# Another order of the calls in all five engine programs of an attention and feed-forward block

## What was changed

The calls of the five programs (TensorE, ScalarE, VectorE, GpSimd, SyncE) stand in a new order, in the start, the loops and the end alike. No function is changed; the calls, their number, the buffers and the waits in them are the same. Lines of the loops, and some of the start:

```diff
@@ TensorE, start
             setup_first()
+            setup_attn()
+            setup_peak()
+            setup_row()
             setup_mod()
-            setup_attn()
-            setup_row()
-            setup_peak()
...
@@ TensorE, loop over b, u = 2 * b, gp = 8 * b
                 out_project(u - 2)
+                maxima(u + 1, 2)
                 down(u - 3, 0)
-                maxima(u + 1, 2)
                 transposes_d(u - 4)
+                scores(gp + 3, 0, 2)
                 transposes_a(b + 1)
-                scores(gp + 3, 0, 2)
                 down(u - 3, 1)
                 maxima(u + 1, 3)
                 transposes_b(u - 2)
                 keys(u - 4)
+                max_rows(u + 1)
                 scores(gp + 3, 2, 4)
-                max_rows(u + 1)
                 project(u + 2)
+                context(q)
+                scores(gp + 4, 0, 2)
+                context(q + 1)
+                scores(gp + 4, 2, 4)
+                scores(gp + 5, 0, 2)
                 receptance(u - 4)
-                scores(gp + 4, 0, 2)
-                context(q)
-                scores(gp + 4, 2, 4)
-                context(q + 1)
+                maxima(u + 2, 0)
                 up(u - 2, 0, 1)
-                maxima(u + 2, 0)
+                maxima(u + 2, 1)
                 up(u - 2, 1, 2)
-                maxima(u + 2, 1)
-                scores(gp + 5, 0, 2)
+                scores(gp + 5, 2, 4)
                 out_project(u - 1)
-                scores(gp + 5, 2, 4)
+                scores(gp + 6, 0, 2)
                 values(b + 1, 0)
-                scores(gp + 6, 0, 2)
+                scores(gp + 6, 2, 4)
                 values_b(u - 4)
-                scores(gp + 6, 2, 4)
...
@@ VectorE, loop
-                scale_x(b + 4)
-                shift_x(b + 4)
-                stats_h(b + 4)
-                low_qk(u + 7)
...
+                low_qk(u + 5)
+                shift_x(b + 3)
                 divide(u + 3)
                 low_b(u + 1)
                 add_y(u)
+                stats_h(b + 3)
...
@@ GpSimd, loop (b starts at 3 before, at 2 after)
-                difference(u - 3)
-                rstd_x(b + 2)
-                rstd_b(u - 1)
-                select(gp + 6)
...
+                rstd_x(b + 3)
+                select(gp + 14)
+                difference(u - 1)
+                rstd_b(u + 1)
```

More of the change, by code:

```diff
@@ L558, in _ @@
             warm(5, 1)
+            maxima(0, 2)
+            setup_f1()
             warm(6, 1)
             warm(7, 6)
-            maxima(0, 2)
+            maxima(0, 3)
             warm(8, 10)
[L563 to L567, removed]
             max_rows(0)
@@ L571, in _ @@
             values(0, 1)
+            scores(0, 0, 2)
+            warm(9, 3)
+            warm(10, 3)
             maxima(1, 0)
-            scores(0, 0, 2)
+            warm(11, 3)
             warm(12, 3)
+            maxima(1, 1)
             warm(13, 1)
-            maxima(1, 1)
+            warm(14, 6)
             maxima(1, 2)
-            warm(14, 6)
+            warm(15, 4)
             maxima(1, 3)
+            warm(16, 1)
+            warm(17, 5)
             transposes_a(1)
-            warm(15, 4)
             scores(0, 2, 4)
@@ L592, in _ @@
             scores(3, 2, 4)
-            warm(16, 1)
             scores(4, 0, 2)
-            maxima(2, 0)
-            warm(17, 5)
-            maxima(2, 1)
             warm(18, 1)
             scores(4, 2, 4)
-            values(1, 1)
+            maxima(2, 0)
+            warm(19, 12)
+            maxima(2, 1)
+            warm(20, 2)
+            warm(21, 2)
             scores(5, 0, 2)
@@ L603, in _ @@
             scores(5, 2, 4)
+            values(1, 1)
+            scores(6, 0, 2)
             maxima(2, 2)
[L605 to L608, removed]
+            setup_bias()
             maxima(2, 3)
@@ L620, in _ @@
             context(3)
+            maxima(3, 0)
+            warm(25, 1)
+            warm(26, 1)
+            maxima(3, 1)
+            maxima(3, 2)
+            warm(27, 3)
+            warm(28, 1)
             scores(8, 2, 4)
-            warm(25, 1)
-            maxima(3, 0)
-            setup_bias()
             scores(9, 0, 2)
             scores(9, 2, 4)
[L627 to L634, removed]
             transposes_a(2)
             out_project(0)
+            scores(10, 0, 2)
+            warm(29, 4)
+            maxima(3, 3)
+            setup_f2()
+            warm(30, 7)
             scores(10, 2, 4)
-            setup_f2()
-            maxima(3, 3)
+            transposes_b(0)
+            scores(11, 0, 2)
             warm(31, 1)
-            scores(11, 0, 2)
             max_rows(3)
@@ L644, in _ @@
             scores(11, 2, 4)
-            transposes_b(0)
             project(4)
+            context(5)
             scores(12, 0, 2)
-            context(5)
+            up(0, 0, 1)
+            maxima(4, 0)
             warm(32, 2)
+            up(0, 1, 2)
+            maxima(4, 1)
             warm(33, 2)
             warm(34, 1)
-            maxima(4, 0)
-            up(0, 0, 1)
             warm(35, 3)
-            maxima(4, 1)
-            up(0, 1, 2)
+            warm(36, 4)
             scores(12, 2, 4)
-            warm(36, 4)
             out_project(1)
+            warm(37, 1)
             scores(13, 0, 2)
-            warm(37, 1)
             warm(38, 3)
@@ L668, in _ @@
             warm(41, 7)
+            warm(42, 5)
             scores(13, 2, 4)
-            max_rows(4)
             scores(14, 0, 2)
-            warm(42, 5)
+            warm(43, 6)
+            up(0, 3, 4)
             scores(14, 2, 4)
             scores(15, 0, 2)
-            warm(43, 6)
+            max_rows(4)
+            scores(15, 2, 4)
             project(5)
+            values(2, 0)
+            values(2, 1)
+            scores(16, 0, 2)
             warm(44, 7)
-            scores(15, 2, 4)
-            values(2, 0)
             transposes_b(1)
[L681 to L685, removed]
             context(6)
             context(7)
+            scores(16, 2, 4)
+            scores(17, 0, 2)
             up(1, 0, 1)
+            maxima(5, 0)
             down(0, 0)
-            maxima(5, 0)
+            maxima(5, 1)
+            up(1, 1, 2)
+            scores(17, 2, 4)
+            scores(18, 0, 2)
             down(0, 1)
[L692 to L697, removed]
             scores(18, 2, 4)
             scores(19, 0, 2)
+            out_project(2)
             scores(19, 2, 4)
+            up(1, 2, 3)
+            maxima(5, 2)
+            up(1, 3, 4)
             context(8)
-            out_project(2)
-            maxima(5, 2)
             transposes_a(3)
+            transposes_d(0)
             down(1, 0)
-            transposes_d(0)
             maxima(5, 3)
@@ L725, in _ @@
             up(2, 1, 2)
-            out_project(3)
             values(3, 0)
+            up(2, 2, 3)
+            maxima(6, 2)
+            up(2, 3, 4)
+            values(3, 1)
+            transposes_d(1)
+            scores(23, 0, 2)
             for b in range(3, 7):
@@ L731, in _ @@
                 q = 4 * b
[L732 to L737, removed]
                 context(q - 2)
@@ L745, in _ @@
                 context(q - 1)
+                scores(gp, 0, 2)
                 receptance(u - 5)
-                scores(gp, 0, 2)
                 scores(gp, 2, 4)
-                transposes_b(u - 3)
                 scores(gp + 1, 0, 2)
@@ L806, in _ @@
             scores(NG - 8, 0, 2)
+            scores(NG - 8, 2, 4)
             receptance(9)
-            scores(NG - 8, 2, 4)
             scores(NG - 7, 0, 2)
+            scores(NG - 7, 2, 4)
             down(10, 1)
@@ L813, in _ @@
             values_b(9)
-            scores(NG - 7, 2, 4)
+            maxima(NU - 1, 1)
             up(11, 0, 1)
-            maxima(NU - 1, 1)
             up(11, 1, 2)
+            scores(NG - 6, 0, 2)
             out_project(NU - 4)
-            scores(NG - 6, 0, 2)
+            context(2 * NU - 4)
+            maxima(NU - 1, 2)
             up(11, 2, 3)
-            context(2 * NU - 4)
+            maxima(NU - 1, 3)
             up(11, 3, 4)
-            maxima(NU - 1, 2)
+            max_rows(NU - 1)
+            scores(NG - 6, 2, 4)
+            down(11, 0)
+            scores(NG - 5, 0, 2)
             transposes_d(10)
[L825 to L830, removed]
             scores(NG - 5, 2, 4)
@@ L836, in _ @@
             scores(NG - 3, 0, 2)
+            keys(10)
+            scores(NG - 3, 2, 4)
             receptance(10)
-            scores(NG - 3, 2, 4)
-            scores(NG - 2, 0, 2)
             up(NU - 4, 0, 1)
-            scores(NG - 2, 2, 4)
-            out_project(NU - 3)
             up(NU - 4, 1, 2)
             context(2 * NU - 3)
+            scores(NG - 2, 0, 2)
+            out_project(NU - 3)
             values_b(10)
             up(NU - 4, 2, 3)
+            up(NU - 4, 3, 4)
+            scores(NG - 2, 2, 4)
```

(187 more changed lines are left out.)

437 lines of the change are left out of this document (207 added, 230 removed).

## What the kernel has to compute

```python
# x: (8, 512, 256), 16 heads of 16, window 128, all float32
h = layernorm(x) * (1 + ca) + sa              # sa..gb: silu(c) @ wmod, per batch
# attention block on h:
a = layer_norm(h, ln1_w, ln1_b)
q, k, v = a @ Wq + bq, a @ Wk + bk, a @ Wv + bv
scores = einsum('bhld,bhmd->bhlm', q, k) / 4 + bias   # bias: causal, 128 back
h = h + einsum('bhlm,bmhd->blhd', softmax(scores), v) @ Wo + bo
h = h + gelu(layer_norm(h, ln2_w, ln2_b) @ W1 + b1) @ W2 + b2     # 256 -> 1024 -> 256
x = x + ga * h
# mixing block on the result:
h = layernorm(x) * (1 + cb) + sb
xr, xk = mu_r * h + (1 - mu_r) * h_prev, mu_k * h + (1 - mu_k) * h_prev
out = x + gb * sigmoid(xr @ W_r.T) * (square(relu(xk @ W_k.T)) @ W_v.T)
```

## Baseline

| | |
|---|---|
| time, median of 3 runs | 705.54 us (700.68 to 708.05) |
| profiled execution | 701.29 us, span 699.5 us |
| TensorE matmul busy | 609.8 us (87%) |
| VectorE busy | 422.4 us (60%) |
| ScalarE busy | 460.5 us (66%) |
| GpSimd busy | 260.7 us (37%) |
| mean granted TensorE clock | 0.961 |
| DMA | 55.84 MB, mean 80 GB/s |

### Its profile

One profiled execution on the slowest core, in us unless ns is written; L12 is line 12 of the kernel. 1 busy time (PEld: TensorE's weight loads), 2 busy tenths in 40 slices (PEclk: granted clock), 3 DMA queues, 4 the chain that ended last, 5 costly groups with the idle time before them and its releaser, 6 DMA issues.

```text
span 699.5 us, 18109 instructions
## 1 busy us (share of the span) xinstructions
PE 609.8 (87%) x7006; PEld 479.4 (69%) x7006; DVE 422.4 (60%) x847; ACT 460.5 (66%) x767; POOL 260.7 (37%) x482
## 2 busy tenths in 40 slices
PE   5796789898879998989988998899898978989886
PEld 2575567677757776767766676677666766878775
DVE  4684464666755677568675767466846356446553
ACT  2542546387595868677877786777868667864642
POOL 3210423205352357225550645154514324723431
PEclk9996998899989999999999999899999999999999
DMA  5525232412040524132413332223312322011110
GB/s 181 216 70 149 76 91 58 114 49 56 14 115 15 135 59 126 47 114 78 109 54 101 94 97 66 85 79 74 96 40 74 101 61 70 27 54 39 38 39 31
DMA packets 63523, 55.84 MB, mean 80 GB/s; under 512 B 14459, under 2 KB 52669, under 8 KB 63438
## 3 DMA queue, kind: packets, MB, share of 16 engines
q1 hardware_dynamic: 60454, 52.64, 26.9%
q10 hardware_dynamic: 2984, 2.05, 1.1%
HBM read 22.31 MB, written 4.49 MB: 38 GB/s over the span
## 4 chain that ended last, share of the span: by engine, by line
PE 53%; DVE 16%; ACT 12%; issue 9%; DMA 5%; POOL 4%; SPq 1%; ACTq 0%; DVEq 0%; POOLq 0%
PE bank L344 7%; DVE nmax L1523 5%; PE bank L223 4%; PE quad L318 4%; PE quad L365 3%; PE bank L439 3%; PE bank L463 3%; PE bank L451 3%; PE bank L413 2%; PE bank L414 2%; PE bank L415 2%; PE quad L286 2%; ACT bank L1015 2%; DVE mixed L1616 2%; PE bank L396 2%
## 5 line engine op out<-in xcount | busy, mean ns | idle before, releaser
L964 ACT ACTIVATE p<-quad,scale_s 128x576 f32<-128x576 f32 (+1 forms) x95 | 75.8, 804 | 34.0 <-PE quad L318 33.2
L344 PE MATMUL bank<-p,v_blk 128*32 128x192 f32 (+2 forms) x1024 | 80.1, 310 | 3.5 <-POOL p L2158 1.7
L318 PE MATMUL quad<-q_st,k_st 100*128 100x192 f16 (+3 forms) x576 | 59.6, 234 | 24.1 <-DVE nmax L1523 17.9
L1523 DVE TENSOR_REDUCE nmax<-quad 128x8 f32<-128x1032 f32 x64 | 78.9, 1234 | 2.2
L348 PE MATMUL quad<-p,sel 128*32 128x192 f32 (+2 forms) x1024 | 80.0, 311 | 0.0
L1015 ACT ACTIVATE bank<-bank,bias,scale_g 128x256 f32<-128x256 f32 x128 | 63.5, 533 | 21.5 <-PE bank L398 21.2
L2153 POOL TENSOR_SCALAR_AFFINE_SELECT p<-p 128x448 f32<-128x448 f32 x64 | 39.4, 616 | 99.3 <-ACT p L964 97.0
L396 PE MATMUL bank<-bt_hi,w_hi 128*128 128x256 f16 x256 | 70.1, 274 | 5.8 <-DVE hid_lo L1583 2.6
L1520 DVE COPY_PREDICATED quad<-later,quad 128x248 f32<-128x248 int16 x64 | 26.8, 419 | 79.8 <-PE quad L286 79.7
L344 PEld LDWEIGHTS bank<-p,v_blk 128*32 128x32 f32 x1024 | 58.5, 111 | 22.0 <-issue 7.1
L413 PE MATMUL bank<-w_hi,hid_hi 128*128 128x256 f16 x256 | 72.1, 282 | 1.2 <-DVE hid_lo L1583 1.2
(11 more groups left out here) (218 smaller groups left out, 1473.7 us busy)
## 6 DMA issues: line engine op xcount, KB each, us to landing
v_blk<-vn SPq DMA_DIRECT2D x64, 128.0 KB, 2.8
k_st<-kt_hi SPq DMA_DIRECT2D x120, 64.0 KB, 2.0
rb<-den_rows SPq DMA_DIRECT2D x16, 256.0 KB
x<-x SPq DMA_DIRECT2D x16, 256.0 KB, 3.0
out<-x SPq DMA_DIRECT2D x16, 256.0 KB, 2.4
q_st<-qt_hi SPq DMA_DIRECT2D x120, 32.0 KB, 1.9
k_st<-kt_lo SPq DMA_DIRECT2D x60, 64.0 KB, 2.0
xa<-x SPq DMA_DIRECT2D x7, 512.0 KB, 4.5
```

Of the source, the lines that this page charges most:

```text
L318: last = e.matmul(bank[:, c0:c0 + w], k_st[0:MR, half, j, s * P:(s + 1) * P], q_st[0:MR, half, j, s * KW + q0:s * KW + q0 + w], start=True ...
L344: e.matmul(bank[32 * j:32 * j + 32, s * KW:s * KW + w], v_blk[:, half, s, 2 * j * HD:2 * (j + 1) * HD], p32[(2 * q + i) % SLOTS][:, c:c + ...
L964: e.activation(p32[gp % SLOTS][:, c0:c0 + 2 * w].rearrange("p (n c) -> p n c", n=2), quad[:, b0:b0 + 2, 0:w], ACT.Exp, scale=scale_s[:, 1: ...
L1523: e.tensor_reduce(nmax[:, :, :, qt].rearrange("p a j -> p j a"), quad[:, :, 2 * QB - 2:2 * WIN].rearrange("p j (c a) -> p j a c", a=2), AX ...
```

## A guess before measuring

TensorE was taken to bound the steady part, score maxima and their PSUM banks the first 245 us. Four times the loop's gaps (8 us) plus 3 us, from 699.5 profiled and 705.5 median, gave about 693 us, range 680 to 707.

## Timing with the edit

The edit saved 3.3% of the run time.

| | before | after |
|---|---|---|
| time, median | 704.84 us (4 runs, 700.68 to 708.05) | 681.05 us (4 runs, 678.86 to 683.07) |
| profiled execution, span | 701.29 us, 699.5 us | 681.7 us, 680.0 us |

The ratio is 0.9665, with a 95% interval of 0.9605 to 0.9726: faster, by some 24 us. The traces are 19.5 us apart, as the profiled execution of before was one of its quicker ones.

What follows compares the result with a forecast made beforehand.

Steps and rivals of the forecast that it cites:

- TensorE bounds the loop and its gaps are what can be gained: Steady part: matmuls fill 66.65 of a batch's 73.8 us; with nothing added or removed, the gain is one of gaps.
- an up behind the second maxima covers its wait, 1.3 us a batch: Loop, 372 to 378 us: an up on another ring covers VectorE's second reduction, counted as 1.3 us for each batch.
- the sum: Whole kernel: gaps removed four times give 8 us, other moves and the start 3 us, from 699.5 profiled and 705.5 median.
- 0.7 us a batch at the transposes of the next batch: Loop, 352 to 356 us: scores ahead of transposes and maxima ahead of down cut TensorE's 1.18 us idle, counted as 0.7.
- Eight us for the loop: Steady part: removing the waits at the second maxima (1.3 us) and the transposes (0.7 us) four times gives 8 us.
- Three us for the start, VectorE's and GpSimd's moves together: VectorE's earlier second-half projection, GpSimd's selects ahead of a difference, and the start: 3 us gained together.
- the exchange between maxima and their reductions: First 245 us: score maxima on VectorE and their PSUM banks set the pace; no separate size given.
- The way to the other side: Up's residues fall behind VectorE's reductions; eight half batches lose 1.5 us each, start gains nothing: about 717 us; slower 0.15.

## Review

### Why the prediction was right in its direction and short in its size

The change moved calls only, and the kernel went from 704.84 to 681.05 us. The main cause is that the new order gives TensorE other work while VectorE reduces the maxima of the scores, which fill all four banks of the ring that the scores use too. TensorE's waits that end with a reduction fell from 38.4 to 19.8 us over the span. Three of four stretches gained and one lost: with the start put back to the old order the kernel took 668.83 us (12.2 less), with the middle (57 to 217 us) 698.47 (17.4 more), with the loop 691.19 (10.1 more), with the end 690.71 (9.7 more). These sum to 25 us, against the 24 of the whole change. That they fit so well is in part luck: the middle's 17.4 is 10.8 between the two traces, and the kernel before, run again beside these, had medians from 700.14 to 707.23.

- **That TensorE bounds the loop and its gaps are what can be gained: right.** A batch went from 73.8 to 70.7 us with the same 819 to 821 matmuls, and TensorE's 7006 matmuls took 604.0 us in all, not 609.8.
- **That an up behind the second maxima covers its wait, 1.3 us a batch: right, slightly small.** With the two maxima of the loop put back behind their ups, and nothing else, the kernel took 687.00 us. That is 6.0 for four batches, a mean of 1.5; the wait of the scores is 2.0 us in the old order and 0.50 in the new one.
- **What the sum left out of this term: the clock.** With only the pairs put back, the granted clock was 0.50 to 0.51 behind all four places (1.2 GHz, the lower of its two levels). The kernel before had it at 0.52 from 304.1 to 307.5 us, but at 1.00 behind the same 2.0 us wait at 376, so such a wait is not always followed by a fall. In the new order it stands at 1.00 over the whole loop, against 0.98. What this is worth is open: with the pairs put back TensorE's busy time in a batch grew by about 1 us and its idle time hardly, but a batch of the kernel before, from its transposes to those of the next, took 73.4 us without a fall and 73.8 with one. The Trainium skill, TensorE: Matmul & The Clock Gate, Part 1, has these two levels and says that activity releases the lower one; the rows agree: from 376.2 to 379.6 us TensorE was busy throughout at 0.51, and behind that the clock was whole.
- **0.7 us a batch at the transposes of the next batch: the wait went, the gain is not shown.** TensorE stood 1.18 us there and stands not at all now, but in the same batch a new wait of 1.20 us came up 3.7 us ahead, where a maxima waits for VectorE. Nothing was tried alone here.
- **Eight us for the loop: near in size, not by these terms alone.** The stretch with three of its four pairs is worth 10.1 us, and the pairs are some 4 of that by the traces. The rest comes from moves that the sum did not price.
- **Three us for the start, VectorE's and GpSimd's moves together: this is the step that failed, twice over.** The start itself lost 12 us: the first transposition of maxima went from 45.1 to 57.5 us. SyncE's new order issues 3.75 MB of weights ahead of a 16 KB transfer that VectorE needs, which landed at 35.3 us, and VectorE's new order puts batch 1's scaling, which waits for it, ahead of the residue that TensorE waits for; TensorE stood for 10.69 us. The middle gained 17 us when measured by putting it back, 10.8 between the two traces. The prediction had named what paces this part, the exchange between maxima and their reductions, and put no price on it; TensorE's waits on reductions there fell from 14.1 to 8.4 us.
- **The end: all but one pair of it not in the sum, and worth 9.7 us.** The sum counted the loop's four passes, and the pair of the fourth falls in this stretch; it is most of the scores' wait on the reduction, 2.6 us in the old order and 0.5 in the new one. What brought the other 7 or 8 us is open.
- **The way to the other side, that down and the transposes wait for residues on VectorE and each half batch loses 1.5 us: it did not come.** Each stretch behind the start is shorter.

So the range (680 to 707) held by 1 us, and its middle was 12 us high: it missed 12 us of loss at the start and 27 of gain in the middle and the end, for which it had allowed 3. That the two misses have opposite signs is luck.

What stays open is the middle from the inside. The old order of its last quarter alone cost 5.2 us, that of the rest 13.0, of which about 6 is a wait of VectorE for a transfer that neither kernel has. A knot that the trace of before showed plainly (TensorE 2.3 us idle ahead of an up that waits for VectorE, which is busy with the next batch) was worth nothing when only VectorE's seven calls were put back: 681.15 us. That the maxima of half batch 1 with little between them cost 4.3 us is shown (24.70 us before, at a mean clock of 0.72, and 20.40 after, at 1.00); the rest is not attributed to single moves.

### What to carry to other kernels

When only an order changes, cut the span at points that both traces share (the same call, not the same time), and cost each stretch apart: a sum that looks at the steady loop alone misses starts and ends, which here weighed more than the loop. Putting a stretch back gives its price only as far as it fits what surrounds it. Behind an operation that takes every bank of a ring, put work that uses another ring: taking 1.5 us off such a wait gave back 1.5 us. Count waits over the whole stretch, not at one place: a wait that goes can come up again a few us ahead. And read all the programs together: an order that gains with its partners can lose much with an old partner, as GpSimd's old order did (14 us) by holding ScalarE for 12.

### What the hardware showed that was not expected

- A small transfer landed late behind large ones issued ahead of it. The modulation rows (16 KB) took 7.56 us from issue to landing behind 3.75 MB of weights, and the issue of the x load ahead of them kept SyncE for 4.58 us, where that of a weight took 0.47 and that of the same x load 0.37 in the kernel before.
- A stretch at half the clock need not lengthen a batch, or costs up to some 2 us. In the kernel before, the batch with the clock at half from 304.1 to 307.5 us took 73.8 us from its transposes to those of the next, and the next one, with the clock whole, 73.4. TensorE was busy for 67.2 us in the first and 65.9 in the second, and idle for 6.6 and 7.5. The third, with a mean clock of 0.93, took 76.6. With the loop's order put back, a batch without such a stretch took 72.7 us, and two with one each 74.5 and 74.2.
- VectorE's shifts of a batch take longer while GpSimd adds rows. In the trace of before the four shifts at 176 us (batch 3) took 4.00 us, and after, with GpSimd masking instead of adding for most of them, 2.26; at 44.5 us, with GpSimd idle, 1.66.

```profile
176.16 4.00 DVE L1484 SCALAR_TENSOR_TENSOR h<-h,rs_x,mod_a 128x256 f32<-128x256 f32 x4
...
176.61 1.44 POOL L2175 TENSOR_TENSOR x<-x,row_b 128x512 f32<-128x512 f32 x1
178.00 1.48 POOL L2168 TENSOR_TENSOR h<-h,row_b 128x512 f32<-128x512 f32 x1
```

The Trainium skill, GPSIMD Engine Reference, Specifications, has the SBUF interfaces of GpSimd shared with VectorE, with contention for instructions of two SBUF inputs, as these are. The rows agree, with 4.00 us beside GpSimd's additions and 1.66 with GpSimd idle. No run shows that this slowness moved the kernel's time.
